# Queries stage: the transpose of x and its gate columns as one fp32 matmul of 192 columns

**Profile.** One profiled execution on the slowest core, in us unless ns is written; L12 is line 12 of the kernel. 1 busy time (PEld: TensorE's weight loads), 2 busy tenths in 40 slices (PEclk: granted clock), 3 DMA queues, 4 the chain that ended last, 5 costly groups with the idle time before them and its releaser, 6 DMA issues. The chain is left out here.

```text
span 9536.2 us, 227064 instructions
## 1 busy us (share of the span) xinstructions
PE 7608.3 (80%) x63295; PEld 6796.0 (71%) x63295; DVE 7432.4 (78%) x22922; ACT 5111.4 (54%) x14354; POOL 6520.8 (68%) x8672
## 2 busy tenths in 40 slices
PE   4999999989899999989457587877877888367676
PEld 3888888888888888888446466666666666256444
DVE  4999999989898898989714689989989989615322
ACT  2666666678888888888400155445445445300122
POOL 2777777767777777777421698888888889322443
PEclk9999999999999999999756799999999999756666
DMA  5222222223333333333133699899898898232899
GB/s 214 75 75 71 75 75 71 75 77 105 100 105 99 103 103 104 102 103 105 44 85 90 236 325 310 306 322 313 305 319 313 306 321 306 96 91 83 346 400 384
DMA packets 1039338, 1701.80 MB, mean 178 GB/s; under 512 B 224241, under 2 KB 554609, under 8 KB 1001329
## 3 DMA queue, kind: packets, MB, share of 16 engines
q1 hardware_dynamic: 906864, 1232.71, 39.5%
q10 hardware_dynamic: 82432, 308.59, 8.8%
q0 software_dynamic: 49152, 151.04, 4.1%
HBM read 1238.83 MB, written 452.04 MB: 177 GB/s over the span
## 5 line engine op out<-in xcount | busy, mean ns | idle before, releaser
L1686 PE MATMUL ps_conv<-cv_parts,cv_band 128*128 128x127 f16 (+1 forms) x12288 | 1519.8, 228 | 311.5 <-DMA cv_band<-bands 191.4
L1686 PE MATMUL ps_conv<-cv_signs,cv_band 128*128 128x127 f16 (+1 forms) x12288 | 1516.0, 227 | 5.5 <-issue 5.5
L1686 PEld LDWEIGHTS ps_conv<-cv_parts,cv_band 128*128 128x128 bf16 x12288 | 1002.1, 102 | 513.1 <-issue 221.7
L1686 PEld LDWEIGHTS ps_conv<-cv_signs,cv_band 128*128 128x128 f16 x12288 | 998.8, 102 | 6.1 <-issue 6.1
L845 PE MATMUL ps_queries<-ctx,qa_qt 128*128 (+1 forms) x4096 | 834.5, 349 | 191.9 <-ACT qa_qt L900 113.1
L1820 DVE SCALAR_TENSOR_TENSOR cv_x<-ps_conv,unscale,cv_x 128x128 f32<-128x128 f32 x2048 | 836.1, 478 | 174.0 <-PE ps_conv L1686 153.9
L1735 ACT ACTIVATE cv_parts<-cv_norm 128x512 f16<-128x512 f32 x512 | 322.8, 631 | 1181.8 <-POOL cv_norm L1938 1174.7
L845 PEld LDWEIGHTS ps_queries<-ctx,qa_qt 128*128 128x128 f32 x4096 | 683.4, 196 | 296.6 <-issue 137.5
L1936 POOL TENSOR_TENSOR cv_norm<-cv_x,cv_mean 128x512 f32<-128x512 f32 x512 | 790.5, 1544 | 98.2 <-DVE cv_parts L1874 80.6
L886 ACT ACTIVATE qa_qp<-qa_qb,qa_bias,qa_sc 128x128 f32<-128x128 f32 x2048 | 841.9, 491 | 9.2 <-POOL qa_bias L980 9.2
L248 PE MATMUL ps_keys<-wk,ka_x 128*128 128x192 f32 x4096 | 841.8, 328 | 0.0
(11 more groups left out here) (286 smaller groups left out, 21246.5 us busy)
## 6 DMA issues: line engine op xcount, KB each, us to landing
cv_band<-bands SPq DMA_DIRECT2D x1024, 594.0 KB, 6.0
ka_x<-in_x SPq DMA_DIRECT2D x128, 1024.0 KB, 4.8
qa_x<-in_x SPq DMA_DIRECT2D x128, 1024.0 KB, 5.1
x_rows<-qa_x SPq DMA_DIRECT2D x512, 256.0 KB, 2.3
cv_x<-x_rows ACTq DMA_DIRECT2D x256, 512.0 KB, 6.3
x_rows<-cv_x ACTq DMA_DIRECT2D x256, 512.0 KB, 6.8
tc_x<-x_rows SPq DMA_DIRECT2D x512, 256.0 KB, 9.0
out<-tc_o POOLq DMA_DIRECT2D x512, 256.0 KB, 6.2
```

The costliest lines, as they stand in the source:

```text
L1686: last = nc.tensor.matmul(out[:, to], weights.bitcast(BF16) if kind == 0 else weights, moving, start=dy == 1 and step == 0, stop=dy == 2 a ...
```

**Old kernel.**

- Time, median of 3: 9526.78 us (9522.05 to 9535.74)
- The profiled execution: 9537.82 us, span 9536.2 us
- Queries stage, first to last TensorE instruction on its PSUM tile: 2006.4 to 4662.3 us
- TensorE matmul, busy over the span: 7608.3 us (80%)
- VectorE, busy over the span: 7432.4 us (78%)
- ScalarE, busy over the span: 5111.4 us (54%)
- Matmuls with identity, turn of x: 2048, median: 279 ns
- Matmuls with gate weights: 4096, median: 275 ns
- Matmuls of the query projection: 4096, median: 326 ns

**Computes.**

```python
qp = ratio * (jnp.exp(qd - q_diag - jnp.max(qd, axis=-1, keepdims=True)) + EPS_KERN)
d_inv = 1.0 / jnp.einsum('nim,nm->ni', qp, ksum)
out = jnp.einsum('nme,nim,ni->nie', ctx, qp, d_inv)
x = x + out.transpose(0, 2, 1).reshape(N, C, H, W) * RES_SCALE
t = x.reshape(N, C, H * W).transpose(0, 2, 1)
logits = jnp.einsum('bsd,ed->bse', _ln_t(t), gate_w) + gate_b      # 64 gate columns
```

**Patch.** The program's transpose with the identity and its matmul with the gate weights become one matmul, whose moving operand is a new SBUF tile `turn` with the identity in 128 columns and the gate weights in 64. Its PSUM columns are the same as before. The tile is filled by two VectorE copies ahead of the stage.

```diff
@@ queries @@
         dinv = sb("qa_dinv", [128, 2, 2, 2])
+        turn = sb("qa_turn", [128, C + E])
...
+        with nc.Block() as block:
+            @block.vector
+            def _(dve):
+                nc.vector.tensor_copy(turn[:, 0:C], k.ident[:, :])
+                nc.vector.tensor_copy(turn[:, C:C + E], k.wg[:, 0, :])
...
                         for t in range(4):
                             tt = 4 * (s2 % 4) + t
                             bank, col = ps[:, 2 + 4 * (t // 2), :], (C + E) * (t % 2)
-                            tile = x[:, c, 128 * tt:128 * tt + 128]
-                            nc.tensor.transpose(bank[:, col:col + C], tile, k.ident[:, :])
-                            last = nc.tensor.matmul(bank[:, col + C:col + C + E], tile, k.wg[:, 0, :], start=True, stop=True)
+                            last = nc.tensor.matmul(bank[:, col:col + C + E], x[:, c, 128 * tt:128 * tt + 128], turn[:, :],
+                                                    start=True, stop=True)
                         last.then_inc(x_turned.sem, 1)
```

**Predicted.** The prediction took no engine as bound alone: TensorE, VectorE and ScalarE wait for each other in turn in the queries stage. Of 72 us added on TensorE, half arrives: 9526.8 + 36 = 9563 us, range 9524 to 9600.

**After the run.** New time over old: 1.0024, so close to no change.

Over 20 runs of each kernel the time went from 9527.7 us to 9552.03 us (median; 9542.19 to 9563.02): a ratio of 1.0024, 95% interval 1.0017 to 1.0031. The change makes the kernel slower by 24 us. The forecast was 9563 us, within 9524 to 9600.

What follows compares the result with a forecast made beforehand.

Steps and rivals of the forecast that it cites:

- The sign, and the reason for it: Queries stage, TensorE: a third of weight loads and matmuls goes, yet two 192-column fp32 passes take longer; chance of slower 0.67.
- The size of the added work: Queries stage, TensorE's block of four tiles: 1.28 us against 1.14, so 0.14 us a slot, 72 us over 512 slots.
- The share that arrives: Queries stage: half of the added TensorE time, 36 us, lengthens the kernel; late blocks delay ScalarE's copies and VectorE.
- The cost of the setup: Ahead of the queries stage: two small copies that fill the new tile add about 1 us.
- The other side: Queries stage: added work only fills TensorE's 73 us of waits per 1000; 9528 us, no change; within 0.2% had chance 0.24.

**Why the prediction was right in its result and wrong in its split.**

**Main cause.** The merged matmul takes more TensorE time than the pair that it replaces: 0.15 us more in each of 512 slots, 77 us in all. Only 24 us of it show, because the kernel before was held up elsewhere, by GpSimd, for most of the same time. Where GpSimd is out of the way, most of the 77 us arrive. With a cheaper instruction in GpSimd's row statistics, the change costs 54 us (9497.96 to 9552.19). With the setup block of the new tile in both kernels, which removes 74 us of GpSimd's stops, merging takes the stage from 2601.2 to 2668.9 us, 67.7 us or 88%; for the whole kernel it is about 70 us (a ratio of 0.9951 to the kernel before with the block alone, 1.0024 with both).

**The sign, and the reason for it: right.** It was said that fewer instructions would cost more time, as the two fp32 passes that are left stream 192 columns each, in place of one transpose pass of 128 and two of 64. The block grew as forecast. The clock does not explain the loss: from 2600 to 3600 us the granted clock is 0.96 before and after, from 3600 to 4600 it is 0.97 in both, and from 2010 to 2600 it is 0.97 before and 0.99 after.

**The size of the added work: right, by a mixed measure.** 0.14 us a slot was forecast, 72 us in all, and 0.15 and 77 measured. But the 1.28 us that the forecast took for the new block is from the first load's start to the last one's end, and was set against a distance from start to start. From start to start the block is 1.24 us (+0.10); the other 0.05 us is in the turn of the exponentials behind it.

**The share that arrives: the step that failed.** It was taken as a half, 36 us, because the rest would fill TensorE's waits of 73 us in 1000, made by VectorE's and ScalarE's long instructions. The share was a guess, and that 36 lies near the measured 24 is luck: GpSimd had no place in the forecast, and where it was relieved or did not stop, 54 to 70 us arrived. Cutting VectorE's searches from 2048 columns to 64 did not make more of it arrive: the change then cost 8 us (9478.56 to 9486.16), not 45 to 80. What hid the rest is GpSimd. In the kernel before, GpSimd runs four slots of row statistics and one computation of scales in a train of 18.5 us without a gap (3010.14 to 3028.63 in the timeline) of the 20.8 us that four slots take (2656.4 / 128), and it stops besides 16 times for 4.4 to 5.0 us, 74 us in all, with nothing in the data to wait for. Both weigh on the kernel before far more than on the one with the change:

- With the setup block added alone, these 16 stops are gone and the stage falls from 2656.4 to 2601.2 us. With the merged matmul in both, the block takes the same stops away (72 us), yet moves the stage from 2677.7 to 2668.9 us only, 9559.5 to 9552 us for the kernel, which the intervals (1.0015 to 1.0037 and 1.0017 to 1.0031) don't tell apart. So the 24 us are not a balance of 70 lost and 47 won: merging without the block costs 24 us too (9535.26 to 9559.5).
- With a multiplication in place of GpSimd's power, some 0.8 us less for it in a slot, the kernel before falls by 26 us (9524.07 to 9497.96), while the kernel with the change stays where it was (9552.19 against 9552.03). The change then costs 54 us.
- From 2200 to 4500 us GpSimd waits for ScalarE ahead of 55 of some 112 computations of scales in the kernel before, and ahead of 110 with the change.

Read as two limits, the engines around TensorE and ScalarE's copy of the turned x take about 2669 us with the merging, and GpSimd with its stops holds the stage at about 2656 before; the longer one shows, and the difference is the 13 us between the two profiled executions. This is a reading of the runs and simpler than the kernel. The 2601 us of the kernel with the block alone are not the time of the path through TensorE alone, as GpSimd still waits for ScalarE no more often there (55 times) than before, and VectorE is on both paths: its shorter searches took 56 us from the kernel before and 66 from the one with the change. One more run fits: a matmul of 0.17 us a slot, 87 us, put ahead of the turn of x in the kernel before, took the stage to 2689.6 us, and 2601.2 + 87 is 2688; with lengths uncertain by some 10 us that closeness proves little. The same matmul ahead of the query projection cost 25 us of the whole kernel and not 54, so that path has slack at other places.

**The cost of the setup: the step that was missed.** It was put at about 1 us for two small copies. By itself the block that holds them makes the kernel 47 us faster, and with the merged matmul it changes 7.5 us, which the intervals don't tell from nothing; so this miss hardly touches the forecast time. With the block 198 to 201 packets of instructions are fetched in the stage, and 348 to 357 without (1.62 MB with the change, 2.91 before), and GpSimd's 16 stops are gone. The Trainium skill, in "Runtime: NRT & Kernel Launch", section "Instruction fetch mechanics", says that an engine streams its program in blocks and that a taken branch to an instruction outside the window at hand has to fetch it first, an ifetch stall. The trace agrees as far as it goes: GpSimd's loop starts again every 83 us, the stops lie where a turn ends, and one of 4.54 us (2715.8 to 2720.3) holds two packets of instructions, where none lies at the same place once the block is there. The profile doesn't say which engine a packet is for. That the block moves the engines' programs, and that the place of the loop in memory decides it, was argued and not shown; that TensorE's length does not is shown, as padding its program back to the length before the change left 198 packets and 9553.04 us.

**The other side.** The forecast's rival was that the added work only fills waits, as VectorE and ScalarE set the slot together, and the time stays at 9528 us. It did not: the interval of the ratio, 1.0017 to 1.0031, leaves out no change. But two thirds of the rival's idea held: 53 us of 77 vanished in time that was lost anyway, to GpSimd, which the rival didn't name.

**Open.** VectorE's stop where its loop starts again is 5.3 us at its longest in the kernel before, and 2.6 to 2.8 with either the block or the merging. Its six stops are 29.4 us in all before, 14.6 with the block alone and 15.6 with the merging alone. Why either is enough is not settled, and up to 15 of the 47 us that the block brings may be VectorE's and not GpSimd's. Nor is the small cost of the change with VectorE's short searches settled: GpSimd waits for ScalarE 37 times without the change there and 112 with it, which fits that GpSimd hides the cost, but no run with short searches had GpSimd relieved or the block in both kernels.

**What to carry to other kernels.**

The merge of two matmuls on the same stationary tile saved weight loads here, and paid for it with two fp32 passes over all columns: set the distances from start to start of both shapes side by side (1.24 us against 1.14 here), and count the block behind too (0.49 against 0.44). Where a stage is held by one engine, a change on another shows only what sticks out above it, so measure it once with the first engine relieved. And judge a change's setup by itself: here an extra block ahead of a long loop was worth 47 us in the kernel before, twice the size of the effect under study and of the opposite sign, and next to nothing with the change. It is the kernel with that block and without the merging (9488.05 us) that is the fastest of the ones with the full work.

**What was not expected of the hardware.**

- A block of two small copies ahead of a stage of 2656 us shortened it by 55 us in the profiled executions (47 us by the kernels' medians), with 154 fewer packets of instructions (355 to 201) and without GpSimd's 16 stops of 4.4 to 5.0 us.
- Such a stop can carry a wrong name in the waits: 4.54 us put down to ScalarE's squares, which had ended at 2715.1, 5.2 us before GpSimd went on. The transfers of that stretch told it.
- The same added TensorE matmul cost 54 us at one place of the slot and 25 us at another (ratios 1.0055 and 1.0024).
